# A gated graph cell through a precomputed table: order of the first loads, number of direct groups, number of staging slots

### What is the reference?

```
V, B, N, H = 12501, 2048, 50, 128           # float32
hidden    = emb[items]                       # items: (B, N), emb: (V, H)
input_in  = A[:, :, :N] @ (hidden @ w_in.T  + b_in)  + b_iah
input_out = A[:, :, N:] @ (hidden @ w_out.T + b_out) + b_oah
gi = concat(input_in, input_out) @ w_ih.T + b_ih
gh = hidden @ w_hh.T + b_hh                  # three gates of 128 each
r, z = sigmoid(gi_r + gh_r), sigmoid(gi_i + gh_i)
n    = tanh(gi_n + r * gh_n)
out  = n + z * (hidden - n)                  # (B, N, H)
```

### What does the change do?

The first three adjacency slots are loaded block by block, one block behind each embedding tile from tile 10 to tile 27, instead of all 18 behind tile 20. `w_all` moves from SyncE's queue to ScalarE's, behind the table weights, and the two broadcast biases move from ScalarE's queue to the front of GpSimd's. Direct groups fall from six to four (entries 13, 20, 27 and 34), and staging slots, for table rows and for embedding tiles, rise from six to eight. The table stage has 53 entries instead of 55. The splitting of the gate weights stays at tile 20.

```diff
-TABLE_SLOTS = 6
+TABLE_SLOTS = 8
-ADJ_AT = 20
+SPLIT_AT = 20
+ADJ_FROM = 10
-DIRECT, DIRECT_AT, DIRECT_STEP = 6, 13, 7
+DIRECT, DIRECT_AT, DIRECT_STEP = 4, 13, 7
...
+            def load_block(r, s, half, b):
+                slot = (s // TRIO) % ADJ_SLOTS
+                low, high = SPANS[half][b]
+                at = sum(last - first for first, last in SPANS[half][:b])
+                sp.dma_start(adj[low:high, slot, half, b, :],
+                             adjacency[r * (BODY // TRIO) + s // TRIO, half, at:at + high - low])\
+                    .then_inc(adj_loaded[slot], 16)
+
             def load_adj(r, s):
...
                 for half in range(2):
...
+                    for b in range(3):
+                        load_block(r, s, half, b)
...
-            sp.dma_start(w_all[:, :, :], w_ih.rearrange("n k c -> k n c")).then_inc(gate_weights_loaded, 16)
             for t in range(1, TABLE_TILES):
                 load_emb(t)
-                if t == ADJ_AT:
+                if t == ADJ_FROM:
                     sp.wait_ge(zeroed, 2)
-                    for s in range(0, ADJ_SLOTS * TRIO, TRIO):
-                        load_adj(0, s)
+                k = t - ADJ_FROM
+                if 0 <= k < 6 * ADJ_SLOTS:
+                    load_block(0, k // 6 * TRIO, k % 6 // 3, k % 3)
...
         def _(pool):
+            pool.dma_start(bias_ih[:, :], b_ih.partition_broadcast(128)).then_inc(biases_loaded, 16)
+            pool.dma_start(bias_tab[:, :], b_tab.partition_broadcast(128)).then_inc(biases_loaded, 16)
...
             act.dma_start(w_tab_sb[:, :], w_tab).then_inc(tab_weights_loaded, 16)
-            act.dma_start(bias_tab[:, :], b_tab.partition_broadcast(128)).then_inc(biases_loaded, 16)
-            act.dma_start(bias_ih[:, :], b_ih.partition_broadcast(128)).then_inc(biases_loaded, 16)
+            act.dma_start(w_all[:, :, :], w_ih.rearrange("n k c -> k n c")).then_inc(gate_weights_loaded, 16)
```

More of the change, by code:

```diff
@@ L213, in load_emb @@
                 sp.dma_start(emb_rows[:, s, :, :], emb_v[t]).then_inc(emb_loaded[s], 16)
+            def load_block(r, s, half, b):
[5 more added lines that the diff above has]
+                    .then_inc(adj_loaded[slot], 16)
             def load_adj(r, s):
-                slot = (s // TRIO) % ADJ_SLOTS
                 for half in range(2):
[L218 to L223, removed]
+                    for b in range(3):
+                        load_block(r, s, half, b)
             load_emb(0)
@@ L446, in _ @@
                         store_rows(t - 2)
-                    if t == ADJ_AT:
+                    if t == SPLIT_AT:
                         act.wait_ge(gate_weights_loaded, 16)
@@ L554, in _ @@
                 t = tile_at(i)
-                if i == ADJ_AT + 6:
+                if i == SPLIT_AT + 6:
                     split_weights()
```

### What did one profiled run look like?

The page is one execution under the profiler, slowest core; times in us unless marked ns, Lnnn a source line. Parts: engine busy times, 40 slices in busy tenths (PEclk is TensorE's granted clock), DMA queues, the critical chain, the costliest instruction groups (busy, mean ns, idle before and its releaser), DMA issues.

```text
span 1423.8 us, 29678 instructions
## 1 busy us (share of the span) xinstructions
PE 1397.7 (98%) x8980; PEld 1394.4 (98%) x8980; DVE 1125.7 (79%) x2022; ACT 1010.7 (71%) x2159; POOL 847.8 (60%) x863
## 2 busy tenths in 40 slices
PE   7799999999999999999999999999999999999998
PEld 6799999999999999999999999999999999999998
DVE  6698777877877787787787777778778777777877
ACT  2233877777777777777777777777777777777776
POOL 4000766666666666666666666666666666666660
PEclk9899999999999999999999999999999999999999
DMA  7998999999999999999999999999999999999993
GB/s 286 364 379 353 335 376 340 337 337 337 336 332 334 335 332 343 330 332 338 338 333 337 333 329 337 340 333 331 339 334 333 332 336 328 337 343 330 336 339 110
DMA packets 166758, 472.16 MB, mean 332 GB/s; under 512 B 31360, under 2 KB 81984, under 8 KB 166720
## 3 DMA queue, kind: packets, MB, share of 16 engines
q0 software_dynamic: 65104, 319.00, 65.2%
q1 hardware_dynamic: 94128, 113.30, 24.7%
q10 hardware_dynamic: 7488, 39.39, 6.9%
HBM read 379.29 MB, written 92.27 MB: 331 GB/s over the span
## 4 chain that ended last, share of the span: by engine, by line
PE 97%; SPq 2%; DMA 1%; DVE 1%; ACT 0%; issue 0%; ACTq 0%
PE gate_ps L394 60%; PE agg_ps L377 29%; PE gate_ps L336 6%; SPq L220 1%; PE agg_ps L322 1%; DMA w_all<-w_ih 0%; PE gate_ps L307 0%; DMA emb_rows<-emb 0%; DVE rows L542 0%; DVE diff L606 0%; DVE result L612 0%; DVE clamped L571 0%; PE gate_ps L360 0%; DVE new L587 0%; SPq L213 0%
## 5 line engine op out<-in xcount | busy, mean ns | idle before, releaser
L293 POOL DMA_INDIRECT rows<-table,near_index x808 | 822.2, 1018 | 502.5 <-issue 213.7
L394 PE MATMUL gate_ps<-w_high,x_high 128*125 128x384 f32 x1640 | 593.6, 362 | 1.1 <-ACT gate_ps L465 1.1
L394 PE MATMUL gate_ps<-w_high,x_low 128*125 128x384 f32 x1640 | 554.8, 338 | 0.0
L394 PE MATMUL gate_ps<-w_low,x_high 128*125 128x384 f32 x1640 | 551.0, 336 | 0.0
L377 PE MATMUL agg_ps<-adj,rows 125*128 125x150 f32 x3280 | 485.4, 290 | 0.0
L377 PEld LDWEIGHTS agg_ps<-adj,rows 125*128 125x128 f32 x3280 | 463.5, 189 | 0.0
L457 ACT ACTIVATE x_high<-agg_ps 128x500 fp32r<-128x500 f32 x410 | 244.2, 596 | 163.7 <-PE agg_ps L377 162.8
L475 ACT ACTIVATE rz<-gate_ps 125x512 f32<-125x512 f32 x410 | 244.9, 597 | 144.3 <-PE gate_ps L394 143.0
L587 DVE TENSOR_TENSOR new<-rz,rows 125x256 f32<-125x256 f32 x410 | 174.6, 426 | 193.6 <-ACT rz L475 183.4
L579 DVE TENSOR_TENSOR x_low<-agg_ps,x_high 128x500 fp32r<-128x500 f32 x410 | 278.9, 680 | 46.7 <-ACT x_high L457 6.0
L394 PEld LDWEIGHTS gate_ps<-w_high,x_high 128*125 128x125 f32 x1640 | 304.9, 186 | 1.4 <-DVE x_low L579 1.4
(11 more groups left out here) (40 smaller groups left out, 461.5 us busy)
## 6 DMA issues: line engine op xcount, KB each, us to landing
out<-result SPq DMA_DIRECT2D x205, 256.0 KB
adj<-adjacency SPq DMA_DIRECT2D x548, 75.0 KB
table<-rows ACTq DMA_DIRECT2D x49, 768.0 KB, 5.1
rows<-table,near_index POOLq DMA_INDIRECT x808, 6.0
adj<-adjacency SPq DMA_DIRECT2D x274, 37.5 KB
emb_rows<-emb SPq DMA_DIRECT2D x49, 128.0 KB, 4.7
item<-items POOLq DMA_DIRECT2D x1, 432.0 KB, 5.7
w_all<-w_ih SPq DMA_DIRECT2D x1, 384.0 KB, 6.9
```

The source lines that it names most:

```text
L293: pool.indirect_dma_start(out=rows[:, slot, q, :], out_offset=None, in_=table, in_offset=bass.IndirectOffsetOnAxis(ap=near_index[:, part, ...
L394: last = nc.tensor.matmul(pair[0:HALF, q * BANK:q * BANK + GATES * HIDDEN], x[:, x_slot, 2 * n + q, 0:HALF], w[:, n, :], start=False, stop ...
```

### How fast was the old version?

| | |
|---|---|
| median of 3 runs | 1425.79 us (1425.74 to 1427.54) |
| the profiled execution | 1425.66 us, span 1423.8 us |
| TensorE busy | 1397.7 us, 98% of the span |
| VectorE, ScalarE, GpSimd busy | 79%, 71%, 60% |
| DMA over the whole span | mean 332 GB/s |
| TensorE's waits in the first 200 us | 8.7 us once for an embedding tile (line 322), 4.9 us for the identity, 3.5 us for `w_all`, 1.3 us for VectorE's rows, 1.1 us for ScalarE |
| size of one issue | table store 768.0 KB, embedding tile 128.0 KB, adjacency block 75.0 or 37.5 KB, `w_all` 384.0 KB |
| issue to landing, median | table store 5.1 us, embedding tile 4.7 us, gather from the table 6.0 us |

### Faster or slower?

About level: a run takes 0.35% less time than it did.

| | before | after |
|---|---|---|
| median | 1425.99 us (8 runs, 1425.11 to 1427.54) | 1421.03 us (8 runs, 1420.51 to 1422.45) |
| ratio | | 0.9965, 95% interval 0.9954 to 0.9976 |
| span of the profiled execution | 1423.8 us | 1418.8 us |

The account below looks back on a forecast made before the run. The table stage, with TensorE and DMA both full, was to become DMA-bound: 6.6 us of stall room plus 2 to 3 us from a smoother start, a gain of about 8 us, giving 1418 us, between 1413.5 and 1422.5.

Parts of the forecast that it names:

- Step 1: Table stage: TensorE alone would gain 14 us, but the bytes stay and direct entries become fewer, so it becomes DMA-bound.
- Step 2: Table stage transfers: they win only the stall's room, 6.6 us, plus perhaps 2 to 3 us; gathers start near 130 us.
- the room that the stall had left: Stretches from 60 to 90 us: against 407 GB/s they lack 2.7 MB or 6.6 us.
- a smoother start: Transfers of the table stage: a smoother start, with deeper staging, may add 2 to 3 us.
- Step 3: Behind groups 0 to 3: group 4's aggregation can begin at about 137 us; TensorE arrives a little earlier and waits.
- the halved clock behind the old wait: Table stage, behind the 8.7 us embedding-tile wait: some 1.5 us at the halved clock, removed by the change.
- The strongest way to no gain: Table stage: embedding tiles starve, several short waits with halved clock replace the one, group 4's wait adds 8 us; about 1427 us.

### Why was the prediction right, and where its sum was off?

The prediction was 1418 us, in a range of 1413.5 to 1422.5; 1421.03 us was measured. Direction and mechanism held, and the gain was 5.0 us where 8 were forecast.

**The main cause.** Before, SyncE issued 18 adjacency blocks in one row ahead of an embedding tile. In the chain of the kernel before (start us, us, what; SPq is SyncE's queue, and line 220 issues a block):

```profile
43.15 1.43 SPq L220
...
63.45 0.60 SPq L220
...
64.16 2.21 DMA emb_rows<-emb
66.41 0.69 PE agg_ps L322 x2
67.10 3.20 PE gate_ps L336 x12
```

The 18 issues took 20.9 us (43.15 to 64.05), though their 1.15 MB are only 2.8 us at 407 GB/s. One took 1.0 to 1.6 us while the table's stores ran and 0.4 to 0.9 us once these had dried up; why, no run shows. TensorE waited 8.7 us for the tile behind them, and between 20 and 120 us the DMA moved 375 GB/s. With one block behind each embedding tile, as in the whole change, it moved 403. With the interleaving alone, on the kernel before, the time was 1420.39 us against 1425.89, a gain of 5.5 us. The whole change gives 5.0 us, so the interleaving is the measured outcome, and the rest of the change, taken together, adds nothing to it that shows. With the interleaving alone, too, the gain is no more than a part of the wait: TensorE turned from the table to the groups at 128.9 us instead of 133.9, since 4.6 us of waiting for embedding tiles were left, in four waits at full clock. It waited for no gather.

**Step 1: the stage becomes bound by transfers, so TensorE's gain does not count in full.** Right. TensorE ended the table 11.1 us earlier (14 us were forecast), the gathers from the table, which begin once its last store has landed, began only 7.9 us earlier. A kernel with a third of the table's products left out and the same transfers settles it: TensorE waited 19.4 us for embedding tiles instead of 2.1, the last store was issued 5.1 us earlier, but the gathers began at 130.0 us instead of 131.2, and the time was 1420.09 us (one run). VectorE, which the prediction did not name, was as full as TensorE, 95 of the 100 us from 20 to 120 us; it was busy for 81 in that kernel, so it did not set the time either. The Trainium skill ("DMA: Bandwidth & Descriptors", section "Where 436 GB/s comes from") gives about 435 GB/s for the ports of SBUF, and says that between HBM and SBUF the HBM side binds, at about 358 GB/s per core, which is a stack's 716 GB/s divided by two cores. The 414 GB/s of the kernel with less work stay below the first; the second did not bind this one core, which moved 403 and 414 GB/s for 100 us.

**Step 2: the room that the stall had left, 2.7 MB or 6.6 us, plus 2 to 3 us for a smoother start.** The room was right: 403 against 375 GB/s over 100 us is 2.8 MB, 6.9 us at 407 GB/s. The start was too large: in the first 20 us the DMA moved 0.4 MB more than before (244 and 234 GB/s in the two stretches of 10 us against 238 and 198), by the same rate an estimated 1.0 us, and TensorE's first product of the gate weights came at 8.55 us instead of 9.05. So the gathers began at 131.2 us where about 130 was forecast.

**Step 3: group 4, the first that gathers from the table, would be ready at about 137 us, and TensorE would wait a little.** It was aggregated at 137.91 us, after a wait of 4.3 us. "A little" did not follow from the prediction's own sum: 14 us earlier than 144.73 is 130.7 us, 6 us ahead of 137. TensorE came at 133.6 us, 11.1 us earlier than before: two waits for embedding tiles, 2.1 us, were left, and behind the longer one, 1.9 us, the slow clock took as much again (one entry's products took 3.17 us instead of 1.77).

**The term that was left out: what the new wait does to the clock.** After the wait of 4.3 us the granted clock was 0.58 of full in the next stretch of 4 us, mostly the lower of its two levels (1.2 and 2.4 GHz). The aggregation of group 4 took 1.70 us instead of 1.02 and the gates behind it 3.27 instead of 2.10, together 1.85 us. The sum then closes: 7.7 us forecast for group 4 (144.73 to 137), less 0.9 for its later arrival, less 1.85, is 4.95 us. The prediction counted the halved clock behind the old wait as a gain and forgot it behind the new one. The Trainium skill ("TensorE: Matmul & The Clock Gate", section "What's actually happening") says that the throttled level is the default and that activity releases it; the rows behind the waits agree: the clock fell after the wait of 8.7 us before and after those of 1.9 and 4.3 us in the kernel after, and stayed at 1.00 where the old wait had become four pieces of at most 1.3 us. The first 10 us of the kernel after do not show it: the granted clock there is 1.00, with TensorE busy for 2.13 us.

**What the prediction did not ask: whether four direct groups are better than six.** Direct groups are the first groups, whose rows are computed on the spot, so that they need no gather from the table. Two entries fewer save TensorE 2 times 1.98 us, 4.0 us, and with the moved loads they cost a wait of 4.3 us and 1.85 us of clock (5.1 and 1.9 us with six slots). With six direct groups and six staging slots beside the moved loads the kernel took 1419.76 us; with four direct groups and six slots 1422.03 us, 2.3 us more on the same chip. So a part of the gain was given back by the change itself. With four direct groups and eight slots alone, on the kernel before, it took 1424.15 us, ratio 0.9991 (0.9981 to 1.0): 7.6 us earlier at the end of the table, under 2 us at the end, hardly clear of no gain.

**The strongest way to no gain** was that embedding tiles starve behind stores and adjacency blocks. They do come later (median from issue to landing 6.4 us instead of 4.7, at most 13.5), but TensorE waited only 2.1 us for them. With less work on TensorE the starving was full, 19.4 us, and the time was no worse in its one run, since the engines of the DMA stayed busy meanwhile (414 GB/s).

Open: whether the two more slots do anything (1421.03 us with eight, 1422.03 with six, intervals that overlap), and what the moved weight and bias loads are worth.

### What carries over to other kernels?

Where TensorE and DMA are both full, price a removed wait in bytes: here the gain came to what the DMA engines had not moved while the wait lasted, not to the wait. Transfers in one queue that something urgent stands behind go out one by one between the urgent ones: what held the queue here was the time to issue them, 20.9 us, and not their bytes alone. Work that covers a latency (here the direct groups behind the last store) is worth the latency and the slow clock after it, not only its own time: before it is cut, find when the first uncovered transfer lands and when it is wanted.

### What did the runs show of the hardware that was not expected?

Cutting TensorE's work per table entry, by leaving out a third of the products, changed the DMA's rate over the stage from 403 to 414 GB/s and no more; the median time from issue to landing of a 128 KB embedding tile rose from 6.4 to 12.0 us with it, while the tile's bytes and its queue were the same.
